# The prologue of a graph-attention and product-key-memory kernel, rewritten in four blocks

## The chip, the cores and the metric

The kernel runs on one core of one Trainium2 chip. The metric is device time in microseconds, the median of the runs; lower is better.

## The reference

The input x has 2048 nodes of 128 features, adj is a 2048x2048 matrix of zeros and ones. Two layers are added to x in turn.

```
# layer 1: graph attention, 4 heads of 32, on the normalized x
h = layernorm(x) @ W;  src, dst = per head h.a[:32], h.a[32:]
e = leaky_relu(src[n] + dst[m], 0.2), masked where adj[n, m] == 0
x = x + layernorm(softmax(e) @ h) * gamma + beta
# layer 2: product-key memory attention, 8 heads of 128
q = (x' @ Wq) / sqrt(128)            # x' = layernorm(x)
sim = (x' @ Wq_pk) . pk_keys         # 2 halves of 128 keys per head
16 best of each half -> 16 best sums of the 256 -> weights (softmax), indices
k, v = weighted sums of the 16 rows keys_table[indices], values_table[indices]
x = x + causal_attention(q, k, v) @ Wo
```

For every node and head 16 rows of 256 values are gathered from memory by index.

## The kernel before

The nodes are cut into 16 tiles of 128, one node to a partition. A prologue prepares what all tiles need and takes graph tile 0 through layer 1; then the loop (`over_tiles`, `body`) runs over the 16 tiles and, in each, over the 8 heads of layer 2. In the first eight tiles each head of the loop also carries one of the four heads of a graph tile, two graph tiles per tile, so that layer 1 is ahead of layer 2. Every engine has its own program, and semaphores order them.

Gathers: GpSimd issues, per tile and head, 16 indirect DMAs of 128 rows each into the ring `rows` (line 323, 2048 in all), as soon as VectorE has computed the indices (`choose_a`, `choose_b`) and the ring parts are free again (`row_free`, four parts of four rows). ScalarE begins the weighted sums (`start_sums`) and VectorE goes on with them (`combine`, line 874).

A graph head has these steps. `graph_logits` (lines 643, 644): TensorE writes a 128x512 block of 0.2 times the logits, `src_t[:, j].T @ r_dst`, and adds the mask. `graph_relu` (line 377): ScalarE makes a Relu of it, scaled by 1/0.2 - 1. `graph_piece` (line 829): VectorE adds the two into `u` and takes the maximum. `graph_exp` (line 385): ScalarE's Exp over 128x2048 with the row sum. `graph_out` (lines 611, 650): TensorE transposes `u` in banks of four blocks into `p_x`, ScalarE copies a bank to `pt` (line 371), and TensorE multiplies the blocks by `h_all`. Logits take two banks, `u` two buffers.

The logits must have single precision though their operands are bf16, so src and dst are split into three bf16 thirds each, rows of `r_src` and `r_dst`; `src_t` is, per head and tile, 128 columns of `r_src` with other heads set to zero.

The prologue before, in order. SP issues one load of all of x, then the weights w_t, a_blk, w and adjacency tile 0, and the late weights; ScalarE's queue issues wqpk, keys and the constants. TensorE multiplies wqpk by keys (`wcomb`, line 558). VectorE takes statistics of all 16 tiles (lines 780, 783) and normalizes them (line 789); TensorE transposes (568). A matrix `wrow`, made of wa = W a in three copies, is multiplied by the transposed x (573), so each bank holds the sums with nodes along the free dimension, and VectorE makes the thirds on 128x512 (lines 805 to 811), four times. TensorE makes h (578), ScalarE copies it (352). Then the mask of tile 0 (817, `graph_start`), the four heads one after another, the layer norm and addition (`graph_end_a`, `graph_end_b`), x' of tile 0 (`front_b`), its transpose and similarity (659, 664) and the choices of heads 0 and 1 (900 to 964), of which the first releases the first gather. GpSimd's part of the prologue is two memsets.

## Time and profile before

| | |
|---|---|
| median of 3 runs | 2795.77 us (2790.74 to 2800.51) |
| profiled execution, first to last instruction | 2794.9 us |
| busy: VectorE, GpSimd, TensorE, ScalarE | 2142.9, 2021.2, 1963.4, 1378.2 us |
| indirect DMAs | 2048, mean 980 ns |
| mean granted TensorE clock | 0.766 of full speed |

The profile is of one execution. Its own time is the span of 2794.9 us; the runs' median lies 0.9 us above it. Times in rows are microseconds from the start of the span. L323 is line 323 of the kernel. PE is TensorE's matmul, PEld its weight load, DVE VectorE, ACT ScalarE, POOL GpSimd; a q behind a name is that engine's queue of instructions.

### The profile page before, as it was taken

Reading aid. Unit: us, or ns where it says so; the run is one execution under the profiler, and the core shown is the slowest. Engines: PE = TensorE matmul, PEld = TensorE weight load, DVE = VectorE, ACT = ScalarE, POOL = GpSimd, SP = SyncE. Lnnn points to the kernel's source line nnn. Section 1 sums busy time; section 2 is a strip of 40 time slices with the busy share of each in tenths; the row PEclk is TensorE's granted clock in tenths of the full one; section 3 lists DMA queues with packets and bytes.
Section 4 is the critical chain, followed back from the end, with each engine's and each line's share of the span. In section 5 each row is a group of like instructions: output and inputs, shape, how many; then the busy total and the mean of one; then the engine's idle time right before and its main releaser. Section 6 shows DMA issues by size and latency. Waiting matters only on the chain.

```text
span 2794.9 us, 38843 instructions
## 1 busy us (share of the span) xinstructions
PE 1963.4 (70%) x9066; PEld 1459.3 (52%) x9066; DVE 2142.9 (77%) x8147; ACT 1378.2 (49%) x3054; POOL 2021.2 (72%) x2054
## 2 busy tenths in 40 slices
PE   5567777777778888878845666666666667676666
PEld 4355655555556666666734444444544455454555
DVE  4478887888879888888877777777777777787773
ACT  3456655666557667666553333333333343444332
POOL 2177777777777777777777777777777777777773
PEclk7577767877768778878766777776778888788877
DMA  3033333333333333333333333333333333333331
GB/s 91 32 116 104 118 117 117 117 115 103 117 115 117 116 116 102 116 117 102 103 104 105 104 106 104 104 105 103 104 103 106 104 104 106 105 103 105 106 104 54
DMA packets 106122, 292.59 MB, mean 105 GB/s; under 512 B 33616, under 2 KB 37456, under 8 KB 103760
## 3 DMA queue, kind: packets, MB, share of 16 engines
q0 software_dynamic: 98304, 268.57, 32.3%
q1 hardware_dynamic: 7040, 20.19, 2.1%
q10 hardware_dynamic: 592, 1.86, 0.3%
q8 instruction: 54, 0.88, 0.1%
q14 instruction: 132, 1.08, 0.1%
HBM read 289.44 MB, written 1.05 MB: 104 GB/s over the span
## 4 chain that ended last, share of the span: by engine, by line
POOL 47%; issue 24%; PE 11%; DVE 7%; DMA 6%; ACT 4%; POOLq 1%; DVEq 0%; ACTq 0%; PEldq 0%; SPq 0%
POOL rows L323 47%; DMA rows<-kv,idx 6%; PE p_c L650 4%; PE p_x L611 2%; PE p_o L687 2%; DVE acc_odd L874 1%; PE p_s L676 1%; PE p_s L643 1%; PE p_s L644 1%; ACT v L385 1%; ACT pt L371 1%; DVE v L829 0%; DVE idx L961 0%; PE p_c L664 0%; DMA x<-x 0%
## 5 line engine op out<-in xcount | busy, mean ns | idle before, releaser
L323 POOL DMA_INDIRECT rows<-kv,idx x2048 | 2007.2, 980 | 736.9 <-issue 698.5
L687 PE MATMUL p_o<-pt,v 128*128 128x128 f32 x2560 | 510.8, 369 | 211.2 <-ACT pt L371 211.1
L874 DVE SCALAR_TENSOR_TENSOR acc<-rows,wgt,acc 128x256 f32<-128x256 f32 x896 | 429.9, 480 | 225.9 <-DMA rows<-kv,idx 175.4
L874 DVE SCALAR_TENSOR_TENSOR acc_odd<-rows,wgt,acc_odd 128x256 f32<-128x256 f32 x896 | 428.6, 478 | 223.3 <-DMA rows<-kv,idx 222.1
L687 PEld LDWEIGHTS p_o<-pt,v 128*128 128x128 f32 x2560 | 459.8, 273 | 262.9 <-ACT pt L371 262.9
L611 PE MATMUL p_x<-cst,prob 128*128 128x128 f32 x1280 | 276.0, 375 | 212.7 <-ACT prob L417 212.3
L676 PE MATMUL p_s<-k_t,q_t 128*128 128x512 f32 x640 | 386.2, 743 | 28.2 <-PE p_o L687 18.5
L371 ACT ACTIVATE pt<-p_x 128x512 f32<-128x512 f32 x576 | 327.9, 594 | 135.1 <-PE p_x L611 130.8
L650 PEld LDWEIGHTS p_c<-k_t,pt 128*128 128x128 f32 x2048 | 321.6, 239 | 35.3 <-ACT pt L371 25.6
L611 PEld LDWEIGHTS p_x<-cst,prob 128*128 128x128 f32 x1280 | 218.6, 197 | 231.4 <-issue 130.7
L650 PE MATMUL p_c<-k_t,pt 128*128 128x32 f32 x2048 | 317.7, 311 | 12.2 <-ACT pt L371 11.8
L401 ACT ACTIVATE posx<-pos 128x864 uint16<-128x864 uint32 x128 | 117.7, 920 | 257.0 <-DVE pos L938 257.0
L676 PEld LDWEIGHTS p_s<-k_t,q_t 128*128 128x128 f32 x640 | 138.4, 236 | 177.7 <-issue 177.1
L611 PE MATMUL p_x<-cst,v 128*128 128x128 f32 x1024 | 182.2, 321 | 69.5 <-issue 30.8
L417 ACT ACTIVATE prob<-p_s,neg_max 128x1024 f32<-128x1024 f32 (+1 forms) x224 | 192.8, 866 | 39.4 <-DVE neg_max L978 39.3
L611 PEld LDWEIGHTS p_x<-cst,v 128*128 128x128 f32 x1024 | 148.9, 178 | 104.0 <-issue 61.4
L829 DVE CUSTOM_DVE_ANT_0 v<-k_t,p_s 128x512 f32<-128x512 f32 x256 | 164.7, 678 | 41.4 <-ACT k_t L377 41.2
L643 PE MATMUL p_s<-k_t 128*128 128x512 bf16 x256 | 119.4, 466 | 106.3 <-DVE umax L829 99.9
L410 ACT ACTIVATE wgt<-wgt,wrec 128x16 f32<-128x16 f32 x128 | 39.0, 305 | 260.9 <-DVE idx L964 260.5
L377 ACT ACTIVATE k_t<-p_s 128x512 f32<-128x512 f32 x256 | 140.7, 597 | 24.1 <-PE p_s L644 23.4
L972 DVE TENSOR_REDUCE max_half<-p_s 128x1 f32<-128x1024 f32 (+1 forms) x128 | 134.0, 1082 | 11.7 <-issue 9.7
L426 ACT ACTIVATE o_t<-p_o 128x128 f32<-128x128 f32 x128 | 35.3, 276 | 203.1 <-PEq L690 203.0
(120 smaller groups left out, 2690.2 us busy)
## 6 DMA issues: line engine op xcount, KB each, us to landing
rows<-kv,idx POOLq DMA_INDIRECT x2048, 2.8
v<-adj SPq DMA_DIRECT2D x16, 1024.0 KB, 5.0
out<-x SPq DMA_DIRECT2D x16, 64.0 KB
v<-wqpk ACTq DMA_DIRECT2D x1, 512.0 KB, 5.5
v<-keys ACTq DMA_DIRECT2D x1, 512.0 KB, 10.2
sim<-const_bf ACTq DMA_DIRECT2D x1, 512.0 KB, 11.5
wq_s<-wq SPq DMA_DIRECT2D x1, 512.0 KB, 11.4
wo_s<-wo SPq DMA_DIRECT2D x1, 512.0 KB, 12.5
```

Of the source, the lines that this page charges most:

```text
L323: nc.gpsimd.indirect_dma_start(out=rows[:, k, :], out_offset=None, in_=kv, in_offset=bass.IndirectOffsetOnAxis(ap=idx[:, h, k:k + 1], axis=0),
L371: nc.scalar.activation(pt[:, n % 2, :], p_x[:, n % 2, :], ACT.Copy).then_inc(x_free, 1)
L377: nc.scalar.activation(relu[:, c % 2, :], p_l[c % 2], ACT.Relu, scale=1.0 / ALPHA - 1.0).then_inc(relu_ready, 1)
L417: nc.scalar.activation(prob[:, start:end], p_s[:, start:end], ACT.Exp, bias=neg_max[:, b:b + 1], accum_out=psum_row[:, b, i:i + 1]).then_i ...
L611: last = nc.tensor.transpose(bank[:, i * P:(i + 1) * P], source[:, (4 * g + i) * P:(4 * g + i + 1) * P], ident)
L643: nc.tensor.matmul(p_l[c % 2], src_t[:, j, :], r_dst[:, cols], start=True, stop=False)
L650: blocks(u[p % 2], NT, lambda m, block_t: nc.tensor.matmul(p_c[:, 0:GD], block_t, h_all[:, m, j * GD:(j + 1) * GD], start=(m == 0), stop=( ...
L676: last = nc.tensor.matmul(bank, q_t[:, h % MH, :], k_t[:, c, h % MH, :], start=True, stop=(c < chunks - 1))
L687: blocks(prob, 4 * chunks, lambda m, block_t: nc.tensor.matmul(p_o[:, 0:P], v[:, m, h % MH, :], block_t, start=(m == 0), stop=(m == 4 * ch ...
L829: nc.vector.tensor_tensor_reduce(u[b][:, c * BANK:(c + 1) * BANK], relu[:, c % 2, :], p_l[c % 2], 1.0, LOWEST, ALU.add, ALU.max, umax[:, c ...
L874: ins = nc.vector.scalar_tensor_tensor(to, rows[:, k, :], wgt[:, h, k:k + 1], to, ALU.mult, ALU.add)
L972: return mark(nc.vector.tensor_reduce(max_half[:, i:i + 1], p_s[:, start:end], AX_X, ALU.max))
```

## The change

The prologue is written anew; the loop keeps its program but for `graph_end_b`.

- x comes in four blocks of four tiles, laid out beforehand so that a partition's data is contiguous (2 KB a block). SP issues them first, then the bf16 constants (converted beforehand, ScalarE's conversion goes), adjacency tile 0, beta, gamma, iota, Wq, Wo. ScalarE's queue issues the small constants, a_blk, w_t, w, then wqpk and keys, which now lie in `rows`.
- Per block: `quad_stats`, `quad_std`, `quad_norm`, `quad_transposes`, `quad_xnt`, then `quad_sd`: source and destination sums with nodes on partitions, 8 columns a tile. `quad_split` makes the thirds there, ten operations of 16 elements into the zeroed `split`, which TensorE transposes in bf16 (PE's `quad_split`); `quad_rdst` copies with scale and bias into `r_dst`; `pro_src` makes `src_t`. `r_src`, which only later tiles use, is made after the similarities (`rsrc_block`, `rsrc_copy`), as are blocks 2 and 3 of `wcomb`; block 0 stands in the last head, block 1 behind it.
- The heads of tile 0 use four u buffers (`u_pro`) and four logit banks. Logits, Relu and maxima of heads p+1 and p+2 stand between the transposes and products of head p. Relu writes into u itself. Three of four bank copies go to VectorE, one to ScalarE. The heads' outputs gather in one bank and are normalized from there.
- GpSimd makes the mask of tile 0, adds beta to all of x1, and fills with zeros: `split`, v, and k_t in two parts, the second (`early`) after the last transposes.
- `graph_end_b` is three operations in place of five, as beta is already in x1.
- `graph_start(1, 0)` moves behind the first indices. ScalarE loads the Exp and Sqrt tables ahead by small operations.

```diff
-        wqpk_s = v_hi[0:DKEY, 0:N]
-        keys_s = v_hi[0:DKEY, N:2 * N]
+        rows_flat = rows[:].rearrange("p k d -> p (k d)")
+        wqpk_s = rows_flat[0:DKEY, 0:N]
+        keys_s = rows_flat[0:DKEY, N:2 * N]
         xn = prob
-        resid = pt[:, 0, :]
-        cstb_f32 = sim[:].rearrange("p a b c d -> p (a b c d)")
+        early = k_t[:, 0].rearrange("p h c -> p (h c)")
+        u_pro = u + [early[:, 0:N], early[:, N:2 * N]]
+        split = q_t[:].rearrange("p h n -> p (h n)").bitcast(BF16).rearrange("p (m r) -> p m r", m=NT)
...
+            for c in range(QUADS):
+                sp.dma_start(x1[:, 4 * c:4 * c + 4, :], x_v[:, 4 * c:4 * c + 4, :]).then_inc(ld_x[c], 16)
+            sp.dma_start(cstb[:].bitcast(U16), const_bf).then_inc(ld_cb, 16)
             sp.dma_start(adj_s, adj_v[:, 0, :]).then_inc(adj_in, 16)
+            sp.dma_start(bet[:], beta.partition_broadcast(P)).then_inc(ld_gb, 16)
+            sp.dma_start(gam[:], gamma.partition_broadcast(P)).then_inc(ld_gb, 16)
+            sp.dma_start(iota[:].rearrange("p a b -> p (a b)"), iota16).then_inc(ld_iota, 16)
             sp.dma_start(wq_s[:], wq).then_inc(ld_late, 16)
             sp.dma_start(wo_s[:], wo.rearrange("(h d) n -> d h n", d=D)).then_inc(ld_late, 16)
...
-            nc.gpsimd.memset(k_t[:, 0:2].rearrange("p q h c -> p (q h c)"), 0.0).then_inc(pool_zero, 1)
+            nc.gpsimd.memset(split.rearrange("p m r -> p (m r)"), 0.0).then_inc(split_zero, 1)
+            pool.wait_ge(adj_in, 16)
+            nc.gpsimd.tensor_scalar(mask[1], adj_s, 0.0, MASKED, ALU.is_le, ALU.mult).then_inc(mask_ready, 1)
+            pool.wait_ge(mask_ready, 1)
+            pool.sem_inc(adj_free, 1)
+            pool.wait_ge(ld_gb, 32)
+            pool.wait_ge(xn_done, QUADS)
+            nc.gpsimd.tensor_tensor(x1[:], x1[:], bet[:].unsqueeze(1).to_broadcast([P, NT, D]), ALU.add).then_inc(x1_beta, 1)
             nc.gpsimd.memset(v[:, 0:NT // 2].rearrange("p t h d -> p (t h d)"), 0.0).then_inc(pool_zero, 1)
+            nc.gpsimd.memset(k_t[:, 1].rearrange("p h c -> p (h c)"), 0.0).then_inc(pool_zero, 1)
+            pool.wait_ge(x_ready, 4 * GH)
+            nc.gpsimd.memset(early, 0.0).then_inc(pool_zero, 1)
+            pool.wait_ge(wc_made, 4)
...
+            act.dma_start(cst[:], const).then_inc(ld_c, 16)
+            act.dma_start(ab_s, a_blk).then_inc(ld_w, 16)
+            act.dma_start(wt_s, w_t).then_inc(ld_w, 16)
+            act.dma_start(w_s, w).then_inc(ld_w, 16)
             act.dma_start(wqpk_s, wqpk).then_inc(ld_pk, 16)
             act.dma_start(keys_s, keys).then_inc(ld_pk, 16)
...
+            def wcomb_copy(b):
+                act.wait_ge(wc_made, b + 1)
+                nc.scalar.activation(wcomb[:, b * BANK:(b + 1) * BANK], bank_s[b % 2], ACT.Copy).then_inc(wc_done, 1)
+            def rsrc_copy(c):
+                act.wait_ge(rsrc_made, c + 1)
+                nc.scalar.activation(r_src[:, c * BANK:(c + 1) * BANK], p_x[:, c % 2, :], ACT.Identity, bias=is_dst,
+                                     scale=is_src).then_inc(rsrc_done, 1)
...
+            quad_std(0)
+            quad_std(1)
+            quad_xnt(0)
+            quad_std(2)
+            quad_h(0)
+            quad_xnt(1)
+            quad_rdst(0)
+            pro_src()
+            quad_std(3)
+            nc.scalar.activation(neg_max[:, 0:1], zero[:], ACT.Exp)
+            quad_xnt(2)
+            quad_h(1)
+            quad_rdst(1)
+            quad_xnt(3)
+            quad_rdst(2)
+            pro_relu(0, 0)
+            pro_relu(0, 1)
+            quad_rdst(3)
+            pro_relu(0, 2)
+            pro_relu(0, 3)
+            quad_h(2)
+            pro_relu(1, 0)
+            quad_h(3)
+            pro_relu(1, 1)
             for p in range(GH):
...
+                pro_exp(p)
+                if p + 1 < GH:
+                    pro_relu(p + 1, 2)
+                pro_copy(4 * p + 1)
+                if p + 1 < GH:
+                    pro_relu(p + 1, 3)
+                if p + 2 < GH:
+                    pro_relu(p + 2, 0)
+                    pro_relu(p + 2, 1)
+            wcomb_copy(0)
+            nc.scalar.activation(neg_max[:, 0:1], eps[:], ACT.Sqrt)
+            T["c"].up(GH)
             sqrt_step()
+            wcomb_copy(1)
             sqrt_step()
             take_c(xn2_t[:], p_c[:, 0:P])
             for c in range(2):
                 take_sim(0, c)
...
+            wcomb_copy(2)
+            wcomb_copy(3)
+            for c in range(QUADS):
+                rsrc_copy(c)
+            choice_copies(0, 0)
+            weights(0, 0)
+            act.wait_ge(rsrc_done, QUADS)
+            graph_src(1)
+            graph_relu(0, 0, range(2))
+            choice_copies(0, 1)
+            weights(0, 1)
             start_sums(0, 0)
...
+            def pro_logits(p, c):
+                if c == 0:
+                    pe.wait_ge(src_ready, p + 1)
+                if p:
+                    pe.wait_ge(l_free, 4 * (p - 1) + c + 1)
+                else:
+                    pe.wait_ge(rdst_done, c + 1)
+                    if c == 0:
+                        pe.wait_ge(mask_ready, 1)
+                    if c < 2:
+                        pe.wait_ge(h_done, c + 1)
+                    if c == 2:
+                        pe.wait_ge(src_ready, GH)
+                cols = slice(c * BANK, (c + 1) * BANK)
+                nc.tensor.matmul(l_pro[c], src_t[:, p, :], r_dst[:, cols], start=True, stop=False)
+                nc.tensor.matmul(l_pro[c], ident_bf, mask[1][:, cols], start=False, stop=True).then_inc(l_ready, 1)
...
+            pe.wait_ge(ld_w, 48)
+            nc.tensor.matmul(p_o[:, 0:8], wt_s, ab_s, start=True, stop=True).then_inc(wa_made, 1)
+            quad_transposes(0)
+            quad_sd(0)
+            quad_h(0)
+            quad_transposes(1)
+            quad_split(0)
+            quad_sd(1)
+            quad_h(1)
+            quad_transposes(2)
+            quad_split(1)
+            quad_sd(2)
+            quad_transposes(3)
+            quad_split(2)
+            quad_sd(3)
+            pro_logits(0, 0)
+            quad_split(3)
+            for c in range(1, 4):
+                pro_logits(0, c)
+            quad_h(2)
+            quad_h(3)
+            pro_logits(1, 0)
+            pro_logits(1, 1)
+            pe.wait_ge(h_done, 4)
             for p in range(GH):
...
+                if p + 1 < GH:
+                    pro_logits(p + 1, 2)
+                    pro_logits(p + 1, 3)
+                else:
+                    wcomb_block(0)
+                pe.wait_ge(gexp_ready, p + 1)
+                pro_transposes(4 * p)
+                pro_transposes(4 * p + 1)
+                if p + 2 < GH:
+                    pro_logits(p + 2, 0)
+                pro_products(4 * p)
+                pro_transposes(4 * p + 2)
+                if p + 2 < GH:
+                    pro_logits(p + 2, 1)
+                pro_products(4 * p + 1)
+                pro_transposes(4 * p + 3)
+                pro_products(4 * p + 2)
+                pro_products(4 * p + 3)
...
+            wcomb_block(1)
             xn2_transpose(0)
...
+            pe.wait_ge(wc_done, 1)
+            similarity(0)
+            pe.wait_ge(wc_done, 2)
+            similarity(1)
+            wcomb_block(2)
+            wcomb_block(3)
+            for c in range(QUADS):
+                rsrc_block(c)
+            pe.wait_ge(rsrc_done, QUADS)
+            pe.wait_ge(wc_done, 4)
+            graph_logits(0, 0, range(2))
...
+            def quad_split(c):
+                whole = p_o[:, 8 + 32 * c:40 + 32 * c].rearrange("p (m s j) -> p m s j", m=QUADS, s=2)
+                third = [split[:, 4 * c:4 * c + 4, :].rearrange("p m (j s q) -> p m s j q", j=GH, s=2)[:, :, :, :, i]
+                         for i in range(3)]
+                dve.wait_ge(sd_made, c + 1)
...
+                    ins = nc.vector.tensor_copy(third[2][:, :, s], left[:, :, s])
+                ins.then_inc(split_done, 1)
+            def pro_piece(p, c):
+                dve.wait_ge(relu_ready, 4 * p + c + 1)
+                dve.nop(nofuse=True)
+                u_c = u_pro[p][:, c * BANK:(c + 1) * BANK]
+                nc.vector.tensor_tensor_reduce(u_c, u_c, l_pro[c], 1.0, LOWEST, ALU.add, ALU.max,
+                                               umax_pro[:, p, c:c + 1]).then_inc(l_free, 1)
...
-                link(norm_apply(flat, flat))
-                link(nc.vector.tensor_tensor(flat, flat, gam[:], ALU.mult))
-                link(nc.vector.tensor_tensor(flat, flat, bet[:], ALU.add))
-                link(nc.vector.tensor_tensor(x1[:, g, :], x1[:, g, :], flat, ALU.add))
+                dve.wait_ge(std_ready, T["norm"].up())
+                mark(nc.vector.reciprocal(std[:, 1:2], std[:, 0:1]))
+                link(nc.vector.scalar_tensor_tensor(flat, flat, mv[:, 0:1], gam[:], ALU.subtract, ALU.mult))
+                link(nc.vector.scalar_tensor_tensor(x1[:, g, :], flat, std[:, 1:2], x1[:, g, :], ALU.mult, ALU.add))
...
+            quad_stats(0)
+            dve.wait_ge(wa_made, 1)
+            nc.vector.tensor_scalar(wa_s, p_o[:, 0:8], ALPHA, None, ALU.mult).then_inc(wa_done, 1)
+            quad_stats(1)
+            quad_norm(0)
+            quad_stats(2)
+            quad_norm(1)
+            dve.wait_ge(split_zero, 1)
+            quad_split(0)
+            quad_stats(3)
+            quad_norm(2)
+            quad_split(1)
+            quad_norm(3)
+            quad_split(2)
+            quad_split(3)
+            for c in range(4):
+                pro_piece(0, c)
+            pro_peak(0)
+            pro_piece(1, 0)
+            pro_piece(1, 1)
             for p in range(GH):
...
+                pro_copy(4 * p)
+                if p + 1 < GH:
+                    pro_piece(p + 1, 2)
+                    pro_piece(p + 1, 3)
+                    pro_peak(p + 1)
+                pro_copy(4 * p + 2)
+                pro_copy(4 * p + 3)
+                if p + 2 < GH:
+                    pro_piece(p + 2, 0)
+                    pro_piece(p + 2, 1)
...
+            dve.wait_ge(pt_used, BUFFERS + 4 * GH)
+            nc.vector.tensor_tensor(gout[:], p_c[:, 0:P].rearrange("p (j d) -> p j d", j=GH),
+                                    grec[:].unsqueeze(2).to_broadcast([P, GH, GD]), ALU.mult).then_inc(c_free, GH)
+            dve.wait_ge(c_free, GH)
...
+            link(nc.vector.scalar_tensor_tensor(flat, flat, mv[:, 0:1], gam[:], ALU.subtract, ALU.mult))
+            dve.wait_ge(std_ready, T["norm"].up())
+            link(nc.vector.reciprocal(std[:, 1:2], std[:, 0:1]))
+            dve.wait_ge(x1_beta, 1)
+            link(nc.vector.scalar_tensor_tensor(x1[:, 0, :], flat, std[:, 1:2], x1[:, 0, :], ALU.mult, ALU.add))
+            dve.sem_inc(gout_ready, GH)
             norm_stats(x1[:, 0, :])
             front_b(0)
...
+            choose_a(0, 0)
+            dve.wait_ge(ld_iota, 16)
+            choose_b(0, 0)
+            graph_start(1, 0)
+            choose_a(0, 1)
+            choose_b(0, 1)
             settle(T)
```

## Rows read from the trace of the kernel before

**Rows 1.** The page's groups: busy us, mean ns, idle before and its releaser.

```profile
POOL 47%; issue 24%; PE 11%; DVE 7%; DMA 6%; ACT 4%; POOLq 1%; DVEq 0%; ACTq 0%; PEldq 0%; SPq 0%
...
L323 POOL DMA_INDIRECT rows<-kv,idx x2048 | 2007.2, 980 | 736.9 <-issue 698.5
```

**Rows 2.** Line 323's durations min/median/max, and GpSimd's waits: total, times, longest.

```profile
L323 POOL DMA_INDIRECT rows<-kv,idx x2048: 942/949/2003, 127.5 to 2757.7; - x187
...
POOL rows L323 <- issue: 698.5, 1922, 112.9
```

**Rows 3.** DMA issues, 0 to 50 us: count, size, median us to landing.

```profile
v<-wqpk ACTq DMA_DIRECT2D x1, 512.0 KB, 5.5
...
k_t<-w SPq DMA_DIRECT2D x1, 64.0 KB, 8.6
...
x<-x SPq DMA_DIRECT2D x1, 0.5 KB, 11.6
```

**Rows 4.** The page's DMA issues, adjacency tiles over the whole span.

```profile
v<-adj SPq DMA_DIRECT2D x16, 1024.0 KB, 5.0
```

**Rows 5.** Timeline, 0 to 45 us: start, length, instructions.

```profile
0.74 6.92 POOL L312 MEMSET k_t<- 128x8192 f32 x1 [0.29 <-POOLq L1109]
...
11.62 7.19 PE L558 MATMUL p_s<-v 64*128 64x128 f32 x32 [11.62 <-DMA v<-keys]
12.55 3.19 DVE L780 BATCH_NORM_STATS2 k_t<-x 128x6 f32<-128x128 f32 x16 [11.02 <-DMA x<-x]
...
15.78 1.17 DVE L783 BATCH_NORM_AGGREGATE mvx<-k_t 128x2 f32<-128x6 f32 x16
...
17.67 4.19 DVE L789 TENSOR_SCALAR prob<-x,mvx,stdx 128x128 f32<-128x128 f32 x16
...
27.41 0.69 DVE L805 CAST k_t<-p_s 128x512 bf16<-128x512 f32 x1 [4.92 <-PE p_s L573]
...
35.01 2.08 PE L578 MATMUL p_s<-k_t 128*128 128x128 f32 x8 [2.64 <-DVE k_t L811]
...
42.58 1.23 DVE L817 TENSOR_SCALAR v<-v 128x2048 bf16<-128x2048 f32 x1
```

**Rows 6.** Busy time by stretch, 58 to 109 us: each engine, granted clock, DMA.

```profile
58.00:69.00 11.00, 10.70 (x51) 10.08 (x50) 1.55 (x5) 3.45 (x8) 0.00 (x0) 0.50 0.00 0
69.00:81.00 12.00, 9.79 (x58) 6.89 (x57) 2.85 (x9) 6.74 (x11) 0.00 (x0) 0.74 0.00 0
81.00:94.00 13.00, 9.14 (x56) 7.11 (x54) 3.99 (x10) 7.34 (x12) 0.00 (x0) 0.74 0.24 83
94.00:109.00 15.00, 11.93 (x52) 10.57 (x52) 0.00 (x0) 6.42 (x13) 0.00 (x0) 0.56 0.00 0
```

**Rows 7.** Timeline, 47 to 79 us: logits, Exp, products and maxima.

```profile
47.42 0.63 PE L643 MATMUL p_s<-k_t 128*128 128x512 bf16 x1
...
47.84 0.63 PE L644 MATMUL p_s<-v,cstb 128*128 128x512 bf16 x1
...
53.10 2.00 ACT L385 ACTIVATE v<-v,neg_umax 128x2048 f32<-128x2048 f32 x1
...
65.05 3.46 PE L650 MATMUL p_c<-k_t,pt 128*128 128x32 f32 x16
...
71.67 0.69 DVE L829 CUSTOM_DVE_ANT_0 v<-k_t,p_s 128x512 f32<-128x512 f32 x1 [11.56 <-ACT k_t L377]
...
78.52 1.93 PE L650 MATMUL p_c<-k_t,pt 128*128 128x32 f32 x16
```

**Rows 8.** Timeline, 108 to 123 us: from the last head to the first indices.

```profile
108.92 0.20 ACT L359 ACTIVATE gout<-p_c 128x32 f32<-128x32 f32 x1 [2.75 <-PEq L653]
109.22 1.28 ACT L395 ACT_TABLE_LOAD   x1
...
117.70 0.49 DVE L900 MAX8 best<-sim 128x8 f32<-128x128 f32 x2 [3.88 <-ACTq L364]
...
119.77 0.60 ACT L359 ACTIVATE sim<-p_c 128x512 f32<-128x512 f32 x1 [2.23 <-PE p_c L664]
...
122.28 0.92 ACT L401 ACTIVATE posx<-pos 128x864 uint16<-128x864 uint32 x1 [1.92 <-DVE pos L938]
```

More of the change, by code:

```diff
@@ L222, in build @@
         adj_in = sem("adj_in")
[L223 removed]
+        ld_x = [sem(f"ld_x{c}") for c in range(QUADS)]
+        ld_w, ld_pk, ld_c, ld_late = sem("ld_w"), sem("ld_pk"), sem("ld_c"), sem("ld_late")
+        ld_cb, ld_iota, ld_gb = sem("ld_cb"), sem("ld_iota"), sem("ld_gb")
         out_done = sem("out_done")
@@ L473, in _ @@
                 take_sim(0, c)
-            for h in range(2):
-                choice_copies(0, h)
-                weights(0, h)
+            wcomb_copy(2)
[9 more added lines that the diff above has]
+            weights(0, 1)
             start_sums(0, 0)
@@ new lines, in pro_copied, with pro_transposes @@
+            def pro_copied(n):
+                p, g = n // 4, n % 4
+                if g == 1:
+                    pe.wait_ge(pro_copy_a, p + 1)
+                else:
+                    pe.wait_ge(pro_copy_v, 3 * p + (1, 0, 2, 3)[g])
+            def pro_transposes(n):
+                if n > 1:
+                    pro_copied(n - 2)
+                p, g = n // 4, n % 4
+                for i in range(4):
+                    m = 4 * g + i
+                    last = nc.tensor.transpose(p_x[:, n % 2, i * P:(i + 1) * P], u_pro[p][:, m * P:(m + 1) * P], ident)
+                last.then_inc(x_ready, 1)
@@ L583, in own_x, with pro_products @@
+            def pro_products(n):
+                pro_copied(n)
+                p, g = n // 4, n % 4
+                for i in range(4):
+                    m = 4 * g + i
+                    last = nc.tensor.matmul(p_c[:, p * GD:(p + 1) * GD], pt[:, n % 2, i * P:(i + 1) * P],
+                                            h_all[:, m, p * GD:(p + 1) * GD], start=(m == 0), stop=(m == NT - 1))
+                last.then_inc(pt_used, 1)
             def own_x():
```

308 lines of the change are left out of this document (174 added, 134 removed).

## The prediction

> **What bounds the kernel now.** I read the page first and ask which engine never stops. VectorE has the largest busy share, but the chain that ended last is nearly half GpSimd, and the costliest group is the 2048 row gathers of line 323: 2007 us busy and 737 us idle before them [rows 1]. The reader is to see how that idle time is made. The trace of that line shows the first gather at 127.5 us and the last at 2757.7 us, each typically 949 ns long [rows 2]; the waits show that of GpSimd's idle time ahead of gathers 112.9 us is one stretch before the first one [rows 2]. What is left, (736.9 - 112.9) / 2047 = 0.30 us, is the gap that stands between any two gathers. So from 127.5 us on GpSimd never waits for anything: 2630 us for 2048 gathers is 1.285 us each, whatever VectorE, ScalarE or TensorE save there. The span is three stretches laid end to end: a prologue of 127.5 us without a gather, 2630 us of gathers, 37 us of tail. Only the first can change its length by this edit, and a microsecond there is a microsecond of the whole, up or down. The span is 2794.9 us; the median of the runs is 2795.8 us, so I add 0.9 us to a span.
>
> The prologue I read in order of time, in four parts: loads, normalization, projections and logit thirds to 45 us [rows 3, 4, 5]; the four heads of graph tile 0 up to 108.9 us [rows 6, 7]; the chain from there to the first gather [rows 8].
>
> **Loads and first part.** Before, VectorE starts at 12.55 us, when one load of all x (short rows, 11.6 us to landing) is there [rows 3, 5]. The change loads four blocks of a quarter each, ahead on their queue, in longer rows, and moves the 1 MB of wqpk and keys behind the small weights. A lone 1 MB adjacency load lands in 5.0 us [rows 4] and the 512 KB of wqpk in 5.5 us [rows 3]; a quarter of x is between 2.5 and 11.6 us. I take 4.7 us, near the wqpk row, so x block 0 is there at 5.5 us. The weights (w: 8.6 us behind other loads [rows 3]) gate the wa product that VectorE meets after block 0; that could cost up to 3 us, and I count it in the range only.
>
> VectorE per block: four statistics at 0.20 us and four aggregates at 0.07 us with their latency, 1.2 us; reciprocal and four normalizations at 0.26 us, 1.3 us [rows 5]. The thirds before were six operations of 128x512 for each of four blocks, 27.41 to 42.6 us, 15.2 us with TensorE mostly waiting [rows 5]. Now they are ten operations of 16 elements a block. No row shows them; a lower bound is the 0.07 us of an aggregate each, 0.7 us, an upper one the old 3.8 us a block. I take 1.6 us, 0.16 each, nearer to the aggregates, as there is so little to stream.
>
> TensorE per block at the lower clock: four transposes 0.9 us, four 8-column products (two passes each, a weight load of 0.22 us a pass as in the products of rows 7) 1.7 us, four h products 2.08 us [rows 5], four bf16 transposes of the thirds 0.5 us (a quarter of the width of a 0.43 us logit, four times, [rows 7]). ScalarE's copy of a bank is 0.60 us plus 0.25 us of hand-over [rows 8]. In order: block 0 normalized at 9.4; transposed 10.3; copied 11.2; source and destination sums 12.9; h 15.0; block 1 transposed 15.9, summed 18.5, h 20.6; block 2 21.5, and its sums 24.1; block 3 25.0; thirds of block 2 25.9, sums of block 3 28.1, its thirds 29.8, transposed and copied 31.0, fourth logits 31.9; two h blocks 36.1; first two logits of head 1 37.8; their Relu 38.7 and, since ScalarE's order puts it behind them, the first Exp (2.2 us [rows 7]) ends at 40.9 us. Were the clock high from 15 us on, TensorE's steps halve and the same chain ends at about 33 us. I take 37 us. The old chain had its first Exp done at 55.2 us [rows 7].
>
> The mask goes to GpSimd. Its cover: the adjacency block issued at about 5 us is down by 13 to 16 us [rows 3, 4] and the first logits want the mask at 23 to 28 us. VectorE took 1.23 us for it, and a GpSimd memset of four times the elements 6.92 us, so 1.7 us for one of this size [rows 5]. Between 1.7 and 6.9 us it is hidden, and I cost it at nothing; without the cover it would cost its length. The Trainium skill, GPSIMD Engine Reference, section 3 (Performance versus the Vector engine), gives 4.5 us on GpSimd against 2.3 us on VectorE for a two-input addition of this size. It speaks against the move; by it mask and beta addition are 4.5 us each and the sum stays the same. The beta addition and the memsets (3.5 us for the last, behind the last transposes) are done before the first indices.
>
> **The four heads.** Before, they are a serial chain: Exp, transposes, products, then the next head's logits, which is why TensorE idles 3 us around each Exp; from 57.8 to 108.6 us they take 50.8 us. Now four u buffers let Exp, Relu and maxima of the next heads lie beside TensorE's work. Per head ScalarE has 2.2 + 4 x 0.6 + 0.6 = 5.2 us, VectorE 4 x 0.77 + 0.2 + 3 x 0.7 = 5.4 us [rows 7, 8]. TensorE becomes the bound. At the lower clock: 16 transposes and 32 product passes fill the stretch 58 to 69 us with 10.7 us, 0.3 of it a logit, so 10.4 us [rows 6]; eight logit products at 0.43 us are 3.4 us more: 13.9 us a head. At the higher clock the product passes are 1.93 us for 16 [rows 7], 3.9 us for 32, the rest halves: 7.3 us. The last head has a wcomb block (7.19 / 4 = 1.8 us at the lower clock [rows 5]) in place of logits. Four heads: 3 x 13.9 + 12.2 = 53.9 us at the lower clock, 3 x 7.3 + 6.5 = 28.4 us at the higher.
>
> So the clock decides. The stretches show two heads at 0.50 and 0.56 of full speed (1.2 GHz) and two at 0.74, a mix of the two levels [rows 6]. It rose in the two middle heads after logits ran straight into transposes, and fell in the idle time around each Exp. Now logits stand among the transposes of every head and that idle time is gone; what has risen should stay. I take one head's worth at the lower level: 28.4 + 6.6 = 35 us, the end at 37 + 35 = 72 us. The Trainium skill, TensorE: Matmul & The Clock Gate, HAM oscillation, says that idle gaps between bursts are what throws a kernel back to the lower clock. The falls of rows 6 agree; by the rule alone all four heads would run high, the second rival. The 10.7 us of unbroken work at 0.50 do not agree.
>
> **From there to the first gather.** Before, 108.9 to 127.45 us; counted from TensorE's end at 108.6 us, 18.9 us. The tile's normalization gets shorter: a table load of 1.28 us moves ahead, mostly hidden before by VectorE's work, and three small operations of about 0.3 us go: 5.2 us become 4.0 us. Transpose, similarity and copy stay 3.8 us, the first choice 4.6 us (117.70 to 122.28) and the rest 5.2 us [rows 8]. But something new stands in ScalarE's queue ahead of choice_copies(0, 0), which wants its inputs 4.6 us after the choice began: two wcomb copies and four r_src copies, waiting for TensorE's wcomb blocks 2 and 3 and four r_src blocks. At the lower clock, from the choice's start (0): similarity(1) ends at 2.0, wcomb blocks 3.8 and 5.6, then r_src blocks and copies, two in flight, to 9.1 us. It is 4.5 us late, and indices and gathers with it; at the higher clock 1.2 us. TensorE comes from an idle stretch, so 4.5 us: 4.0 + 3.8 + 4.6 + 4.5 + 5.2 = 22.1 us. r_src and wcomb were paid earlier before, so this is a move, not an addition. Moving graph_start(1, 0) behind the first indices delays head 1's by 1.2 us, under 20 us of head 0's gathers. The shorter graph_end_b saves VectorE some 0.6 us a graph tile, off the bound: nothing.
>
> **Sum.** First gather at 72 + 22 = 94 us in place of 127.5: 2795.8 - 33.5 = 2762 us.
>
> **Rivals.**
> - Clock mixed, as forecast: 2762 us, 2753 to 2771 with the unknown load and thirds costs. Chance 0.45.
> - Clock high through heads and tail: 33 + 28.4 + 18 = 79.5 us, so 2748 us. For it: no idle gaps. Against: rows 6. 0.15.
> - Clock low throughout: 41 + 53.9 + 22.1 = 117 us, so 2785 us: overlap buys nothing since TensorE itself needs 13.9 us a head, and only the first part is gained. For it: 58 to 69 us, dense and low. 0.20.
> - The overlap does not come about, as Exp of head p+1 sits behind Relus that wait for TensorE: heads cost 50.8 us as before, 37 + 50.8 + 22 = 110 us, 2778 us. Against: by my order that Exp is done 6.2 us after a head's start, before TensorE's 7.3. 0.12.
> - Slower: the gathers change pace. The new graph_end_b puts operations with two inputs in on-chip memory beside them, and gathers did take 0.95 us at best and 2.0 at worst [rows 2]. It decides from 16 ns a gather (33.5 / 2048) and gives, at 22 ns, 2762 + 45 = 2807 us. Against: the median is 949 ns over both halves' different work. 0.03.
> - The same, within 0.3% (8 us, about what runs of this kernel can tell from no change): lows of several steps, 2790 us. 0.05.
>
> The range 2748 to 2785 us holds the first four, 0.92, whose ends are themselves limits. Faster 0.92, same 0.05, slower 0.03.
>
> **What would show it.** The first gather's start (94 us), with 1.285 us a gather after it; VectorE's first statistics near 5.5 us; the first Exp's end near 37 us; the distance of the heads' Exps, 7.3 or 13.9 us, and the granted clock beside them; posx of head 0 waiting for ScalarE's own queue and not for VectorE; the mask ended before the first logits. Wrong it is if gathers wait later on, or the loads crowd each other so that x block 0 is not there before 9 us.

## The result: 0.5% faster, less than half of what was forecast

The changed kernel takes 2783.07 us (median of 9 runs, 2780.84 to 2787.29) against 2794.65 us before on the same chip: ratio 0.9954, 95% interval 0.9944 to 0.9964, so 12.9 us less by the ratio (11.6 us between the medians). Forecast were 33.5 us less. The time lies in the stated range and the direction was right; the size was not. That 2783 us lies near the rival of a low clock throughout (2785 us) is luck: three of the four heads ran at 2.4 GHz.

The page's group of the gathers, busy, mean and idle time before them, answers to [rows 1]:

```profile
L356 POOL DMA_INDIRECT rows<-kv,idx x2048 | 2010.9, 982 | 645.5 <-issue 611.6
```

The gathers' own line answers to [rows 2]: durations min/median/max, first and last start.

```profile
L356 POOL DMA_INDIRECT rows<-kv,idx x2048: 942/949/2004, 111.0 to 2745.0; - x187
```

The frame of the prediction holds: gathers from 111.0 to 2745.0 us, 2634.0 us in place of 2630.2, and a tail of 36.2 in place of 37.2 us. Of the span's 13.7 us (2794.9 to 2781.2), 16.5 come from the first gather; 3.8 go back through the gathers' pace, 1.0 comes from the tail. The first gather is at 111.0 us, and not at 94.

Where the 17 us are, VectorE's timeline from 17 to 46 us shows (start, length, count), beside [rows 5]:

```profile
17.91 7.67 DVE L1024 TENSOR_SCALAR prob<-x,mvx,stdx 128x128 f32<-128x128 f32 x4
...
26.13 0.28 DVE L1041 CAST q_t<-k_t 128x16 bf16<-128x16 f32 x2
...
27.11 1.11 DVE L1024 TENSOR_SCALAR prob<-x,mvx,stdx 128x128 f32<-128x128 f32 x4
...
29.34 0.31 DVE L1034 CAST q_t<-p_o 128x16 bf16<-128x16 f32 x2 [1.12 <-PE p_o L674]
29.69 0.27 DVE L1037 SCALAR_TENSOR_TENSOR k_t<-q_t,p_o 128x16 f32<-128x16 bf16 x2
29.99 9.87 DVE L1041 CAST q_t<-k_t 128x16 bf16<-128x16 f32 x2
39.89 0.27 DVE L1044 SCALAR_TENSOR_TENSOR k_t<-q_t,k_t 128x16 f32<-128x16 bf16 x2
40.19 3.20 DVE L1048 CAST q_t<-k_t 128x16 bf16<-128x16 f32 x2
```

Four normalizations take 7.67 us in block 2 and 1.11 us in block 3, two casts of 16 elements 0.28 us in block 1 and 9.87 us in block 2. They do not stand as idle time: the instructions count as busy while they are held, so VectorE looks occupied. GpSimd's timeline of that stretch:

```profile
17.82 7.10 POOL L334 TENSOR_SCALAR v<-v 128x2048 bf16<-128x2048 f32 x1 [15.28 <-DMA v<-adj]
28.38 4.50 POOL L339 TENSOR_TENSOR x<-x,bet 128x2048 f32<-128x2048 f32 x1 [3.46 <-DVE prob L1024]
32.82 6.98 POOL L340 MEMSET v<- 128x8192 f32 x1
39.74 3.56 POOL L341 MEMSET k_t<- 128x4096 f32 x1
```

The long operations end as GpSimd's end: the normalizations at 25.6 us with the mask (24.9, the last of the four run behind it), the first cast at 39.9 with addition and memset (39.8), the second at 43.4 with the last memset (43.3). The excess is 6.6 + 9.6 + 2.9 = 19.1 us. Not held are the cast from PSUM at 29.34 us, beside the addition, and the two-input operation at 39.89 us, beside a memset. TensorE and ScalarE wait 13 us for the thirds of block 2.

The Exps of the four heads on ScalarE answer to [rows 7]:

```profile
54.79 2.01 ACT L414 ACTIVATE v<-v,neg_umax_pro 128x2048 f32<-128x2048 f32 x1
...
60.90 2.00 ACT L414 ACTIVATE v<-v,neg_umax_pro 128x2048 f32<-128x2048 f32 x1
...
68.11 1.99 ACT L414 ACTIVATE k_t<-k_t,neg_umax_pro 128x2048 f32<-128x2048 f32 x1
...
74.64 2.00 ACT L414 ACTIVATE k_t<-k_t,neg_umax_pro 128x2048 f32<-128x2048 f32 x1 [1.07 <-DVE neg_umax_pro L1060]
```

Busy time by stretch, as in [rows 6] (PE, PEld, DVE, ACT, POOL, granted clock, DMA):

```profile
57.00:64.00 7.00, 7.00 (x56) 5.99 (x57) 4.66 (x12) 4.55 (x8) 0.00 (x0) 1.00 0.00 0
64.00:71.00 7.00, 7.00 (x57) 6.03 (x56) 4.66 (x12) 4.73 (x7) 0.00 (x0) 1.00 0.01 2
71.00:78.70 7.70, 7.35 (x59) 6.63 (x57) 3.45 (x8) 3.78 (x5) 0.00 (x0) 0.97 0.00 1
78.70:89.30 10.60, 10.49 (x49) 9.97 (x48) 2.16 (x4) 2.57 (x4) 3.30 (x1) 0.50 0.00 0
```

TensorE is full. Three heads run at 2.4 GHz, their transposes beginning at 56.9, 64.2, 71.4 and 78.8 us, 7.2 to 7.4 us apart; the last runs at 1.2 GHz and takes 10.5 us.

From TensorE's end at 89.3 us it is 21.7 us to the first gather. ScalarE's part of it, beside [rows 8]; VectorE's positions for the copy to posx were there at 101.2 us:

```profile
100.74 0.60 ACT L400 ACTIVATE wcomb<-p_s 128x512 f32<-128x512 f32 x1 [1.35 <-PE p_s L710]
102.44 0.60 ACT L400 ACTIVATE wcomb<-p_s 128x512 f32<-128x512 f32 x1 [1.11 <-PE p_s L710]
102.99 2.93 ACT L404 ACTIVATE k_t<-p_x,cst 128x512 bf16<-128x512 f32 x4
105.81 0.91 ACT L466 ACTIVATE posx<-pos 128x864 uint16<-128x864 uint32 x1
```

### The profile page after: what moved, and what is told of

Read it like the earlier page. It is cut to its first block, busy times and chain, and to the rows that moved or that the text cites. A ratio compares the mean times of both kernels' runs of the same rounds, so it can differ in the third digit from the quotient of the medians.

```text
span 2781.2 us, 38958 instructions
## 1 busy us (share of the span) xinstructions
PE 1962.1 (71%) x9122; PEld 1468.9 (53%) x9122; DVE 2150.1 (77%) x8138; ACT 1372.0 (49%) x3050; POOL 2038.5 (73%) x2058
## 4 chain that ended last, share of the span: by engine, by line
POOL 46%; issue 24%; PE 12%; DVE 7%; DMA 6%; ACT 4%; POOLq 1%; DVEq 0%; ACTq 0%; PEldq 0%
POOL rows L356 46%; DMA rows<-kv,idx 5%; PE p_c L830 2%; PE p_o L867 2%; PE p_x L792 2%; PE p_s L856 2%; DVE acc_odd L1128 1%; PE p_c L760 1%; ACT pt L437 1%; PE p_c L966 1%; DVE acc L1128 1%; DVE max_half L1226 0%; PE p_c L844 0%; PE p_s L823 0%; ACT k_t L443 0%
## 5 line engine op out<-in xcount | busy, mean ns | idle before, releaser
L867 PE MATMUL p_o<-pt,v 128*128 128x128 f32 x2560 | 518.9, 374 | 213.3 <-ACT pt L437 213.0
L867 PEld LDWEIGHTS p_o<-pt,v 128*128 128x128 f32 x2560 | 467.8, 277 | 264.9 <-ACT pt L437 264.9
L437 ACT ACTIVATE pt<-p_x 128x512 f32<-128x512 f32 x560 | 318.5, 593 | 115.4 <-PE p_x L792 108.9
L830 PEld LDWEIGHTS p_c<-k_t,pt 128*128 128x128 f32 x1920 | 307.6, 243 | 29.4 <-ACT pt L437 21.6
L830 PE MATMUL p_c<-k_t,pt 128*128 128x32 f32 x1920 | 301.1, 313 | 9.3 <-ACT pt L437 9.1
L792 PE MATMUL p_x<-cst,v 128*128 128x128 f32 x960 | 168.8, 318 | 66.0 <-issue 27.5
L482 ACT ACTIVATE prob<-p_s,neg_max 128x1024 f32<-128x1024 f32 (+1 forms) x224 | 192.8, 866 | 37.9 <-DVE neg_max L1232 37.8
L792 PEld LDWEIGHTS p_x<-cst,v 128*128 128x128 f32 x960 | 137.2, 176 | 99.7 <-issue 55.2
L823 PE MATMUL p_s<-k_t 128*128 128x512 bf16 x240 | 108.1, 450 | 89.7 <-DVE umax L1083 83.0
L1083 DVE CUSTOM_DVE_ANT_0 v<-k_t,p_s 128x512 f32<-128x512 f32 x240 | 153.9, 678 | 14.4 <-ACT k_t L443 14.3
L443 ACT ACTIVATE k_t<-p_s 128x512 f32<-128x512 f32 x240 | 130.7, 598 | 11.0 <-PE p_s L824 10.8
## 6 DMA issues: line engine op xcount, KB each, us to landing
rows<-wqpk ACTq DMA_DIRECT2D x1, 512.0 KB, 10.5
```

The source lines that it names most:

```text
L437: nc.scalar.activation(pt[:, n % 2, :], p_x[:, n % 2, :], ACT.Copy).then_inc(x_free, 1)
L443: nc.scalar.activation(relu[:, c % 2, :], p_l[c % 2], ACT.Relu, scale=1.0 / ALPHA - 1.0).then_inc(relu_ready, 1)
L482: nc.scalar.activation(prob[:, start:end], p_s[:, start:end], ACT.Exp, bias=neg_max[:, b:b + 1], accum_out=psum_row[:, b, i:i + 1]).then_i ...
L792: last = nc.tensor.transpose(bank[:, i * P:(i + 1) * P], source[:, (4 * g + i) * P:(4 * g + i + 1) * P], ident)
L830: blocks(u[p % 2], NT, lambda m, block_t: nc.tensor.matmul(p_c[:, 0:GD], block_t, h_all[:, m, j * GD:(j + 1) * GD], start=(m == 0), stop=( ...
L867: blocks(prob, 4 * chunks, lambda m, block_t: nc.tensor.matmul(p_o[:, 0:P], v[:, m, h % MH, :], block_t, start=(m == 0), stop=(m == 4 * ch ...
```

## The experiments

Theory: GpSimd's mask, addition and memsets hold up VectorE's casts and normalizations, which read one tensor of on-chip memory and write another there. Rivals: the loads of that time slow VectorE down; VectorE waited for something else; any VectorE operation is held, wherever GpSimd's work is put.

The runs were made on three chips, on which the kernel before takes 2788.60, 2791.61 and 2787.04 us; a ratio is always to the kernel before on the same chip, and it is the ratio that compares times across chips. First gathers are read from one profile of each.

**GpSimd's addition and memsets moved behind the thirds.**

```diff
-            pool.wait_ge(xn_done, QUADS)
+            pool.wait_ge(split_done, QUADS)
```

> The changed kernel, with GpSimd's beta addition and the memsets of v and k_t held back until VectorE has made the thirds of all four blocks; the mask stays on GpSimd. Theory (GpSimd's work holds up VectorE's operations that read and write on-chip memory only): the casts at 29.99 us (9.87 us) and 40.19 us (3.20 us) fall back to 0.28 us each, the four normalizations at 17.91 us stay at 7.67 us because the mask still runs beside them; the heads' operations of VectorE, which read PSUM, are not held by the memsets that now lie beside them. First gather 111.0 - 9.6 - 2.9 = 98.5 us, time 2783.1 - 12.5 = 2771 us. Rival (VectorE was waiting for something else there, or any operation of VectorE is held by GpSimd's work): either the casts stay long, or the 15 us of GpSimd's work hold up the maxima and copies of the heads instead and the first gather stays at 108 to 113 us, time 2780 to 2785 us.

2766.99 us, ratio 0.9920 (0.9903 to 0.9936); first gather 99.8 us where 98.5 was expected, span 2770.2 us. VectorE and GpSimd:

```profile
20.31 6.59 DVE L1024 TENSOR_SCALAR prob<-x,mvx,stdx 128x128 f32<-128x128 f32 x4
...
28.44 1.11 DVE L1024 TENSOR_SCALAR prob<-x,mvx,stdx 128x128 f32<-128x128 f32 x4
...
40.62 0.69 DVE L1055 CUSTOM_DVE_ANT_0 v<-v,p_s 128x512 f32<-128x512 f32 x1 [0.41 <-ACT v L409]
...
41.34 0.16 DVE L1060 TENSOR_REDUCE neg_umax_pro<-umax_pro 128x1 f32<-128x4 f32 x1
```

```profile
36.22 4.52 POOL L339 TENSOR_TENSOR x<-x,bet 128x2048 f32<-128x2048 f32 x1 [9.97 <-DVE q_t L1048]
40.67 6.93 POOL L340 MEMSET v<- 128x8192 f32 x1
```

The casts are short again, the normalizations beside the mask are not, and the maxima (one input in PSUM) keep their 0.69 us beside GpSimd's work. The reduction at 41.34 us has its only input in on-chip memory and is not held by the memset either (0.16 us, as without it): a single input there is not enough to be held. The rival by which the cost only moves falls.

**The mask on VectorE as well.**

```diff
-            nc.gpsimd.tensor_scalar(mask[1], adj_s, 0.0, MASKED, ALU.is_le, ALU.mult).then_inc(mask_ready, 1)
...
             quad_norm(3)
+            graph_start(0, 1)
             quad_split(2)
```

> As the run before it, and the mask of tile 0 back on VectorE, between the normalization of block 3 and the thirds of block 2. Theory: the normalizations at 17.91 us take 1.11 us too, VectorE pays 1.2 us for the mask; all 19.1 us of held time are gone: first Exp done near 39 us in place of 56.9, first gather 111.0 - 19.1 + 1.2 = 93 us, time 2783.1 - 17.9 = 2765 us. Rival (the 7.67 us came from the loads that still run at 18 to 25 us, not from GpSimd's mask): the normalizations stay long, first gather 99 to 100 us, time 2772 us.

2761.67 us, ratio 0.9901 (0.9884 to 0.9917); first gather 93.9 us. VectorE, the normalizations of blocks 2 and 3 and the mask:

```profile
18.87 1.11 DVE L1020 TENSOR_SCALAR prob<-x,mvx,stdx 128x128 f32<-128x128 f32 x4
...
22.32 1.12 DVE L1020 TENSOR_SCALAR prob<-x,mvx,stdx 128x128 f32<-128x128 f32 x4
23.35 1.22 DVE L1067 TENSOR_SCALAR v<-v 128x2048 bf16<-128x2048 f32 x1
```

Loads run at that time as in the changed kernel: the stretch 18 to 20 us there, then here (the last two numbers are the DMA engines' busy share and GB/s):

```profile
18.00:20.00 2.00, 1.74 (x10) 1.56 (x8) 2.00 (x1) 2.00 (x6) 2.00 (x1) 1.00 1.07 334
```

```profile
18.00:20.00 2.00, 1.74 (x12) 1.41 (x10) 1.92 (x11) 1.74 (x4) 0.00 (x0) 1.00 1.07 356
```

So the rival of the loads falls; in the changed kernel no load moved at all at 22 to 24 and 30 to 34 us, while VectorE was held. The first gather is at the predicted 94 us, but partly by luck: the first Exp is done 2.5 us later than forecast (39.5 for 37) and the heads take 2.4 us less (32.6 for 35). The predicted 2762 us is met as a number only: on this chip the kernel before takes 2788.60 us, so the gain is 27.6 us by the ratio, of 33.5 forecast.

**Another form of the casts.**

```diff
-                    last = mark(nc.vector.tensor_copy(third[1][:, :, s], left[:, :, s]))
+                    last = mark(nc.vector.scalar_tensor_tensor(third[1][:, :, s], left[:, :, s], 1.0, left[:, :, s],
+                                                               ALU.mult, ALU.max))
```

and the same for the last third.

> The changed kernel with GpSimd untouched; the second and third thirds are cast by an operation with two inputs (left * 1 max left) in place of a copy. Theory in its narrow form (what the memset holds up is the single-input copy, as the two-input operation at 39.89 us ran in 0.27 us beside a memset): the long cast at 29.99 us ends with GpSimd's addition near 33 us or sooner and not with the memset at 39.8 us, and the one at 40.19 us takes 0.3 us; first gather 101 to 104 us. Wide form (every operation of VectorE on on-chip memory is held): casts as long as before, first gather 111 us. The Trainium skill, SBUF - State Buffer, says that a two-input operation is held only by a GpSimd operation that reads.

One run, 2773.97 us; first gather 101.4 us. VectorE, while GpSimd adds from 28.46 and sets v from 32.90 to 39.8 us:

```profile
30.08 3.06 DVE L1041 SCALAR_TENSOR_TENSOR q_t<-k_t 128x16 bf16<-128x16 f32 x2
33.17 0.27 DVE L1045 SCALAR_TENSOR_TENSOR k_t<-q_t,k_t 128x16 f32<-128x16 bf16 x2
33.47 0.32 DVE L1049 SCALAR_TENSOR_TENSOR q_t<-k_t 128x16 bf16<-128x16 f32 x2
```

With GpSimd's program unchanged, the two-input form waits for the addition and runs freely beside the memset. The narrow form of the theory holds. 9.6 us of the 19.1 come back through the form of four instructions a block.

The Trainium skill, SBUF - State Buffer, "Who interferes with whom", has this rule: VectorE's copies, casts and tensor_scalars in a mode that uses two ports, and GpSimd's instructions, take a shared pair of ports, and the later one blocks fully; a two-input VectorE operation contends only with a GpSimd operation that reads, and one with at most one input from on-chip memory, outside such a mode, not at all. All three cases are in the rows above, and agree as to who waits (9.87, 3.06 and 0.69 us); the ports themselves no run here shows.

**One part of the change alone: the mask on GpSimd in the kernel before.**

```diff
             nc.gpsimd.memset(v[:, 0:NT // 2].rearrange("p t h d -> p (t h d)"), 0.0).then_inc(pool_zero, 1)
+            pool.wait_ge(adj_in, 16)
+            nc.gpsimd.tensor_scalar(mask[1], adj_s, 0.0, MASKED, ALU.is_le, ALU.mult).then_inc(mask_ready, 1)
+            pool.wait_ge(mask_ready, 1)
+            pool.sem_inc(adj_free, 1)
...
-            graph_start(0, 1)
```

> The kernel before, with one part of the change alone: the mask of tile 0 on GpSimd, behind its memsets, as soon as the adjacency tile is there. Theory: a mask of 7.1 us starts near 16 to 17 us and holds VectorE's 16 normalizations (17.67 us, 4.19 us) until it ends, 23 to 24 us, some 3 to 6 us late, which shift the first gather from 127.5 to 129 to 132 us after the 1.2 us saved. Rival (GpSimd's mask is harmless, the long operations of the changed kernel have another cause): normalizations as before, first gather 126.2 us.

One run, 2797.02 us, beside 2788.6 us for the kernel before; first gather 133.9 us. GpSimd's mask ran from 17.68 for 7.09 us, and VectorE:

```profile
17.91 10.59 DVE L793 TENSOR_SCALAR prob<-x,mvx,stdx 128x128 f32<-128x128 f32 x16
```

10.59 us against 4.19 [rows 5]: 6.4 us, for an edit that removes 1.2 us of VectorE's work. It is the same loss in the other program. The first gather is 6.4 us later, where 129 to 132 us was expected: the 1.2 us do not come back, as the first logits wait for ScalarE's `src_t` and not for the mask. In the kernel before, whose mask was done at 43.8 us:

```profile
46.61 0.58 PE L643 MATMUL p_s<-k_t 128*128 128x512 bf16 x1 [1.94 <-ACT k_t L438]
```

**More of the suspected cost.**

```diff
             nc.gpsimd.memset(v[:, 0:NT // 2].rearrange("p t h d -> p (t h d)"), 0.0).then_inc(pool_zero, 1)
+            pool.wait_ge(pool_zero, 1)
+            nc.gpsimd.memset(v[:, 0:NT // 2].rearrange("p t h d -> p (t h d)"), 0.0).then_inc(pool_zero, 1)
```

> The changed kernel with GpSimd's memset of v (6.98 us) done twice, a wait between the two. If VectorE's casts are held by GpSimd's memsets, one more memset is one more held stretch: VectorE's thirds of block 2 and 3 end 6.9 us later, first Exp near 64 us in place of 56.9, first gather 111.0 + 6.9 = 118 us, span 2788 us. If the long casts have another cause and only happened at the same time, the first gather stays at 111 us, as nothing else waits for the second memset.

TensorE's wait for the memsets counts one more. One run, 2784.85 us; first gather 115.0 us, so 4.1 us later and not 6.9. GpSimd's second memset ran from 40.05 for 6.92 us, and VectorE's casts:

```profile
30.22 9.86 DVE L1043 CAST q_t<-k_t 128x16 bf16<-128x16 f32 x2
...
40.41 6.65 DVE L1050 CAST q_t<-k_t 128x16 bf16<-128x16 f32 x2
```

The second cast is held for one memset in both kernels, now a long one for a short one, 6.65 - 3.20 = 3.5 us; the short one then fell mostly beside TensorE's sums. A further memset costs what is held by it, not its length; the expectation added lengths.

**ScalarE's order.**

```diff
+            choice_copies(0, 0)
             wcomb_copy(2)
             wcomb_copy(3)
             for c in range(QUADS):
                 rsrc_copy(c)
-            choice_copies(0, 0)
             weights(0, 0)
```

> The changed kernel with one thing moved in ScalarE's order: choice_copies(0, 0) stands ahead of the copies of wcomb blocks 2 and 3 and of r_src. Theory of the prediction (these six copies make the first indices 4.5 us late at the lower clock): posx starts when VectorE's positions are there, 4.6 us sooner, and the first gather moves from 111.0 to 106.4 us; span 2781.2 - 4.6 = 2777 us. Rival (the delay is hidden or comes back, as r_src, logits and weights of head 0 now come later and GpSimd waits for ring parts in head 1): the first gather moves, but an idle stretch of several us shows in GpSimd's gathers, span 2780 us or more.

One run, 2775.82 us, span 2773.9 us. The copy to posx started with VectorE's positions, and the gathers followed:

```profile
99.10 0.92 ACT L466 ACTIVATE posx<-pos 128x864 uint16<-128x864 uint32 x1 [1.86 <-DVE pos L1192]
...
104.27 1.15 POOL L356 DMA_INDIRECT rows<-kv,idx  x1 [16.91 <-issue]
```

5.2 us from posx's start to the gather as before; the wait of 4.6 us is gone, and no later stretch without gathers appears: GpSimd's longest idle time ahead of a gather is the 16.9 us of the first. In this run the heads ended 2.2 us sooner (87.0 for 89.2 us: the first Exp 1.4 us sooner at 53.36, as GpSimd's work held VectorE's casts for less, see the last section; the last head 0.8 us shorter), so of the 6.7 us from 111.0 to 104.3 the edit's part is 4.5, as expected.

**All three edits.**

> All three edits: GpSimd's work behind the thirds, the mask on VectorE, choice_copies(0, 0) first. If the held time and ScalarE's queue are two separate losses, they add: first gather 93.9 - 4.6 = 89.3 us, time 4.6 us below that of the run with the first two edits (2760.4 us of span): 2755.8 us of span, a ratio near 0.988 to the kernel before. If they overlap, the first gather stays above 92 us.

2758.59 us, ratio 0.9881 (0.9861 to 0.9900); span 2756.3 us, first gather 86.65 us, where 89.3 was expected. Here the last head stayed at 2.4 GHz: from its Exp (59.22) to GpSimd's memset behind the last transposes (67.42) 8.2 us, against 11.4 us in the run with two edits, and the products behind them took 1.4 us less. Against that the first Exp came 1.9 us later (39.38 for 37.47), so the 4.6 us of ScalarE's order are in it as expected.

**The loads that wa needs first.**

```diff
-            act.dma_start(cst[:], const).then_inc(ld_c, 16)
-            act.dma_start(ab_s, a_blk).then_inc(ld_w, 16)
             act.dma_start(wt_s, w_t).then_inc(ld_w, 16)
-            act.dma_start(w_s, w).then_inc(ld_w, 16)
+            act.dma_start(ab_s, a_blk).then_inc(ld_w, 16)
+            act.dma_start(cst[:], const).then_inc(ld_c, 16)
+            act.dma_start(w_s, w).then_inc(ld_w2, 16)
```

> As the run before it, with the loads that wa needs (w_t, a_blk) issued ahead of the constants and w waited for apart. VectorE idled 2.5 us at 6.2 to 8.7 us for wa, which waited for all three weights. If the loads' order sets this, VectorE's wait falls to about 1 us and the first gather to 88 us; if their landing is set by the blocks of x that fill the DMA engines, nothing moves (within 0.5 us).

One run, 2752.26 us. TensorE's product for wa now waits for two loads in place of three, and h waits for w. VectorE's scaling of wa, with its idle time before, in the run before and in this one:

```profile
10.35 0.17 DVE L1252 TENSOR_SCALAR k_t<-p_o 128x8 f32<-128x8 f32 x1 [4.42 <-PE p_o L873]
```

```profile
6.60 0.17 DVE L1255 TENSOR_SCALAR k_t<-p_o 128x8 f32<-128x8 f32 x1 [0.54 <-PE p_o L876]
```

Most of it is not the order: in the run before, w landed at 9.7 us and w_t, by its issue at 1.68 and 5.2 us to landing, at 6.9 us; the product now starts at 5.97 us, so about 1 us of the 3.7 is left for the order. The first Exp comes 5.0 us sooner (34.41 for 39.38), but the first gather only 0.3 us (86.35), as the last head ran at 1.2 GHz again. Timed:

> The run with the weights ahead again, timed: first gather 86 us; with 2630 us of gathers, 36 us of tail and 1.9 us around the span 2754 us, a ratio near 0.987 to the kernel before. If its 2752 us was chance, it equals the 2758.6 us of the run without the loads' new order.

2747.74 us, ratio 0.9850 (0.9826 to 0.9874), first gather 86.6 us: a little better than the 2754 us and 0.987 expected. By the ratio it takes 42 us less than the kernel before (39.3 us between the medians) and 1.0% less than the changed one.

**The overlap taken out.**

```diff
                 act.wait_ge(u_ready, p + 1)
+                act.wait_ge(pt_used, BUFFERS + 4 * p)
```

> The kernel of the run with the weights ahead, with the overlap of the heads taken out at one point: ScalarE's Exp of a head waits until TensorE's products of the head before it are done. Theory (with the overlap TensorE is the bound at 7.2 us a head): each of three heads gets the Exp (2.1 us), the hand-over and ScalarE's work behind it exposed, 2.5 to 3 us, and TensorE idles there, so the clock falls as in the kernel before: heads 10 to 14 us apart, first gather 86.4 + 8 to 20 us, 95 to 106 us. If the overlap were worth nothing, 86 to 88 us.

One run, 2762.17 us; first gather 101.2 us, 14.6 us later than in the timed run. ScalarE's second to fourth Exp, waiting for the head before:

```profile
44.73 2.00 ACT L412 ACTIVATE v<-v,neg_umax_pro 128x2048 f32<-128x2048 f32 x1 [2.60 <-PE p_c L760]
...
58.51 2.00 ACT L412 ACTIVATE k_t<-k_t,neg_umax_pro 128x2048 f32<-128x2048 f32 x1 [5.17 <-PE p_c L760]
...
71.19 2.00 ACT L412 ACTIVATE k_t<-k_t,neg_umax_pro 128x2048 f32<-128x2048 f32 x1 [7.43 <-PE p_c L760]
```

8.8, 13.8 and 12.7 us apart; the granted clock is 0.66 in 44 to 54 us and 0.50 from there on. The 14.6 us are the exposed waits and the lower clock together; this run does not part them.

**Fillers in the last heads.** Eight products of 512 columns, output unused, where heads 2 and 3 have no logits of later heads.

```diff
                 if p + 2 < GH:
                     pro_logits(p + 2, 0)
+                else:
+                    filler()
...
                 if p + 2 < GH:
                     pro_logits(p + 2, 1)
+                else:
+                    filler()
```

> The kernel of the run with the weights ahead, and in heads 2 and 3, where no logits of a later head are left to do, two logit-like products of 512 columns at each of the two places where earlier heads have them (8 more, their output unused). The last head ran at 1.2 GHz in seven of eight runs of the pipelined form (11.4 us from Exp to the last transposes against 8.2 us in the one where it stayed at 2.4 GHz). If the missing logits are why the clock falls in head 3, its products now take 0.12 us a pass, the fillers cost 8 x 0.22 = 1.7 us, the end comes 3.2 - 0.9 = 2 us sooner in head 3 and the similarities, at the higher clock, up to 2 us more: first gather 82 to 85 us against 86.4. If something else sets it, the last head stays at 0.22 us a pass and the first gather is 87 to 90 us.

2750.70 us, ratio 0.9866 (0.9844 to 0.9889); first gather 84.9 us, 1.7 us sooner than without. The clock of the last head's stretch with fillers, then without:

```profile
56.00:64.00 8.00, 8.00 (x54) 7.10 (x54) 1.43 (x3) 3.60 (x5) 0.00 (x0) 0.79 0.00 1
```

```profile
56.00:66.00 10.00, 10.00 (x59) 9.43 (x58) 2.12 (x4) 3.75 (x6) 0.02 (x1) 0.66 0.00 1
```

Even so the clock fell between the heads and came back: the first eight transposes took 1.97 us, as at 1.2 GHz, the products 0.12 us a pass. One of nine runs without fillers stayed high by itself, so this one run does not settle why the clock falls there. In time the two kernels cannot be told apart.

## Why the prediction was wrong, step by step

- **The frame** (first gather plus 1.285 us a gather plus tail) was right within a few us: over the thirteen profiles the distance from first to last gather is 2622.4 to 2635.3 us (before 2630.2), a pace that adds 5 us or takes 8 away. GpSimd waits nowhere else.
- **Where the 17 us are in the sum**: the first Exp was done at 56.9 us and not at 37, 19.9 us late; the heads took 2.6 us less than forecast and the way to the first gather 0.4 us less.
- **Loads**: x block 0 in use at 4.9 us (5.5 predicted). The wait for wa, left to the range, was 2.5 us, and up to 4.4 us in another run.
- **VectorE's steps**: statistics 1.3, normalization 1.1 to 1.3, thirds 1.55 us a block against 1.2, 1.3 and 1.6. The first Exp was done at 39.5 us in the run without held operations (37 predicted), and at 36.4 to 37.9 us in the four with w_t and a_blk ahead, so that 37 was met only once the wait for wa was gone too.
- **The step that failed** is this one: the mask, hidden "between 1.7 and 6.9 us", was costed "at nothing", and "the beta addition and the memsets" were only asked to be "done before the first indices". I asked whether GpSimd would be late and not what its running does to VectorE. It cost 6.6 us under the mask and 12.5 us under addition and memsets, 19.1 us in all, of which undoing both, with VectorE paying 1.2 us for the mask, gives 17.1 us back (first gather 111.0 to 93.9). The mask itself took 7.10 us, a little above my upper end, and was still in time. [Rows 5] had memset and statistics side by side without harm, but no normalization or cast beside GpSimd's work, and so no row that could bound it. The memset beside the first statistics was this one:

```profile
7.61 6.92 POOL L313 MEMSET v<- 128x8192 f32 x1
```

- By the figure of the Trainium skill (GPSIMD Engine Reference, section 3) that the prediction names, GpSimd's two operations of 128x2048 would take 4.5 us: the addition's 4.50 us agree, the mask's 7.10 us do not.
- **The heads**: 7.2 us a head at 2.4 GHz (7.3 predicted), TensorE full. All four took 32.4 us against 35, with one head at 1.2 GHz as forecast, but the last, not the first, so that the number came out by luck. That "what has risen should stay" was wrong: it fell at about 78 us with TensorE busy throughout. There was no idle gap at that fall, so row and the rule of idle gaps (the Trainium skill, TensorE: Matmul & The Clock Gate, HAM oscillation) differ here, and the row decides.
- **The way to the first gather**: 21.7 us against 22.1, ScalarE's queue 4.6 us late against 4.5. The experiment shows it avoidable.
- The chances had no rival for held operations. The slower rival looked at VectorE and GpSimd side by side, but for VectorE's work slowing the gathers. Their sum rose by 3.8 us, which lies within the 13 us by which the profiles differ anyway, so no run shows such an effect.

## What to carry to other kernels

Work given to an engine that idles is free only if it takes nothing from the busy one while it runs. Before moving something to GpSimd, list VectorE's operations of that stretch by what they do, read and write: here casts and tensor_scalars from on-chip memory to on-chip memory waited for the rest of GpSimd's instruction, even those of 16 elements; one with two inputs waited for the addition and not for a memset; ones with an operand in PSUM did not wait, nor did statistics and a reduction beside a memset. The sign is one instruction with two durations in a trace (0.28 and 9.87 us), and it hides in busy time.
